# A transformer layer with routed experts: straight-line code in place of loops, a later send on GpSimd, another order on VectorE

**Profiler page.** How to read it: one execution, slowest core, us unless ns; L and a number is a source line. 1 busy time by engine, 2 the same in 40 slices (tenths; PEclk the granted TensorE clock), 3 DMA queues, 4 the chain that set the end, 5 groups by cost and what they waited for, 6 DMA issues and landing times.

```text
span 631.3 us, 14225 instructions
## 1 busy us (share of the span) xinstructions
PE 507.6 (80%) x4206; PEld 319.9 (51%) x4206; DVE 421.4 (67%) x880; ACT 408.7 (65%) x539; POOL 411.6 (65%) x464
## 2 busy tenths in 40 slices
PE   4698899889898996998999987788789878878600
PEld 2443344443443442443444436587778777878500
DVE  5678878778786786788689850456556554645453
ACT  2496697787984984887978842156564565455344
POOL 2199498698795795797898662545655454645544
PEclk9699899999997998999999996589999898988955
DMA  5666025044053053053161360222121112111172
GB/s 104 163 200 168 26 75 149 30 120 128 6 151 103 1 150 102 1 139 96 35 174 33 101 201 1 77 64 57 51 56 55 46 50 55 50 46 42 60 287 83
DMA packets 43911, 55.85 MB, mean 88 GB/s; under 512 B 8807, under 2 KB 30937, under 8 KB 43865
## 3 DMA queue, kind: packets, MB, share of 16 engines
q1 hardware_dynamic: 38993, 45.84, 26.0%
q0 software_dynamic: 4352, 9.02, 4.5%
q10 hardware_dynamic: 520, 0.36, 0.2%
HBM read 37.20 MB, written 18.00 MB: 87 GB/s over the span
## 4 chain that ended last, share of the span: by engine, by line
PE 42%; POOL 22%; issue 14%; DVE 8%; ACT 5%; DMA 4%; ACTq 3%; another core or an unknown queue 1%; POOLq 0%; SPq 0%; DVEq 0%
PE misc L548 8%; PE ang L693 8%; PE misc L702 7%; PE ang L493 4%; PE ang L480 4%; POOL feats L1215 4%; POOL qk_f L308 4%; DVE turns L931 3%; POOL expert_dram L1311 3%; POOL parts L312 2%; POOL parts L310 2%; ACTq L291 2%; PE misc L513 2%; PE ang L484 2%; POOL hot L1258 1%
## 5 line engine op out<-in xcount | busy, mean ns | idle before, releaser
L931 DVE TENSOR_SCALAR turns<-ang 128x1024 f16<-128x1024 f32 x128 | 155.4, 1219 | 62.2 <-PE ang L484 28.7
L753 ACT ACTIVATE feats<-ang 128x1024 f32<-128x1024 f32 x128 | 131.9, 1030 | 78.5 <-PE ang L493 58.9
L1215 POOL TENSOR_TENSOR feats<-feats 128x1024 f32<-128x1024 f32 x56 | 107.9, 1930 | 69.0 <-ACT feats L754 68.9
L754 ACT ACTIVATE feats<-ang 128x1024 f32<-128x1024 f32 x128 | 131.6, 1028 | 0.0
L1311 POOL DMA_INDIRECT expert_dram<-feats x72 | 70.9, 985 | 79.3 <-DVE feats L1162 52.3
L693 PE MATMUL ang<-feats 128*128 128x128 f32 x576 | 84.3, 293 | 29.9 <-ACT feats L822 18.1
L822 ACT ACTIVATE feats<-weights_mem 128x1156 f32 x72 | 82.9, 1153 | 22.7 <-DVE feats L1162 17.4
L939 DVE TENSOR_TENSOR feats<-feats 128x1024 f32<-128x1024 f32 x72 | 97.1, 1349 | 0.7 <-issue 0.6
L693 PEld LDWEIGHTS ang<-feats 128*128 128x128 f32 x576 | 75.6, 205 | 35.7 <-issue 32.6
L493 PE MATMUL ang<-turns,negi 128*128 128x512 f16 x256 | 78.7, 389 | 14.7 <-DVE turns L931 12.5
L1125 DVE TENSOR_TENSOR feats<-ang,feats 128x512 f32<-128x512 f32 x72 | 49.6, 689 | 56.2 <-PE ang L693 49.2
(11 more groups left out here) (152 smaller groups left out, 612.9 us busy)
## 6 DMA issues: line engine op xcount, KB each, us to landing
weights_mem<-parts_dram SPq DMA_DIRECT2D x192, 96.0 KB
parts_dram<-parts SPq DMA_DIRECT2D x16, 384.0 KB, 3.2
feats<-routed_dram SPq DMA_DIRECT2D x72, 65.5 KB
feats<-expert_dram SPq DMA_DIRECT2D x16, 256.0 KB, 5.4
x_all<-attn_x SPq DMA_DIRECT2D x8, 256.0 KB, 4.7
weights_mem<-ffn_W SPq DMA_DIRECT2D x8, 256.0 KB, 3.3
out<-feats SPq DMA_DIRECT2D x8, 256.0 KB, 2.0
x_in<-attn_x SPq DMA_DIRECT2D x7, 256.0 KB
```

The source lines that it names most:

```text
L753: act.activation(f[:, 0, :], a, ACT.Sin, scale=TWO_PI)
L754: act.activation(f[:, 1, :], a, ACT.Sin, scale=TWO_PI / 2).then_inc(s["sines"], 1)
L931: dve.tensor_scalar(turns[:, u % 2, :], ang[:, slot(ph, u), :], MAGIC, -MAGIC, ALU.add, ALU.add)\
L1215: pool.tensor_tensor(f, f, f, ALU.mult).then_inc(s["sq_p"], 1)
```

**Starting point.**

| what | before |
|---|---|
| median of 3 runs | 640.67 us (625.71 to 647.37) |
| the profiled execution: its own time, its span | 633.16 us, 631.3 us |
| busy: PE, DVE, ACT, POOL | 507.6, 421.4, 408.7, 411.6 us |
| 410 to 605 us, experts: PE, DVE, ACT, POOL busy | 153.8, 107.6, 106.0, 104.6 us |
| L1311, the send: mean of one, count | 985 ns, 72 |
| L1300, the addition, waited on by L840 from 50 to 600 us | 55.6 us in 50 waits |
| SyncE's DMA queue and other issues, in the chain of waits | issue 14% of the span |

**Task.**

```python
def attn(x):
    q, k, v = heads(x @ Wq.T + bq), heads(x @ Wk.T + bk), heads(x @ Wv.T + bv)
    fmap = lambda z: concat([cos(z @ proj / sqrt(8)), sin(z @ proj / sqrt(8))]) / sqrt(128)
    kv = einsum('blhm,blhd->bhmd', fmap(k), v)
    return einsum('blhm,bhmd->blhd', fmap(q), kv).reshape(x.shape) @ Wo.T + bo

def ffn(x):
    route_w = softmax(x @ Wr + br)                   # 8 experts
    routed = normalized(route_w * top2_mask(route_w))
    h = relu(einsum('bsd,edh->ebsh', x, W1) + b1)    # hidden 512
    return einsum('bse,ebsd->bsd', routed, einsum('ebsh,ehd->ebsd', h, W2) + b2)

x = layernorm(x + attn(x))
out = layernorm(x + ffn(x))
```

**Modification.** The loops of all engines become Python loops, so that the program is straight-line code and every semaphore wait and address is a constant. In the expert stage GpSimd sends tile j after the addition of tile j+3, not of tile j+1. VectorE evicts the transposes (`x_evac_tile`) before it works out where rows go (`targets`), not after.

```diff
+SEND_LAG = 3
-        def tile_steps(eng, steps):
+        def tile_steps(steps):
             last = N_TILES // UNROLL
-            steps(0, True, False)
-            with eng.Fori(1, last - 1) as i:
-                steps(i, False, False)
-            steps(last - 1, False, False)
-            steps(last, False, True)
+            for i in range(last + 1):
+                steps(i, i == 0, i == last)
-        def sequences(eng, body):
-            body(0, 0)
-            with eng.Fori(0, (BATCH - 2) // RING) as i:
-                for r in range(RING):
-                    body(i * RING + (r + 1), (r + 1) % RING)
-            body(BATCH - 1, (BATCH - 1) % RING)
+        def sequences(body):
+            for b in range(BATCH):
+                body(b, b % RING)
...
-            with sp.Fori(1, BATCH - 1) as b:
+            for b in range(1, BATCH - 1):
                 load_x(b + 1)
                 stack(b)
...
             def load_tile(i, r, row):
-                if not isinstance(i, int):
+                if i:
...
-            with sp.Fori(1, N_TILES // UNROLL) as i:
+            for i in range(1, N_TILES // UNROLL):
...
                         output(*back(i, r, 1))
                     if not tail:
+                        if not (r >= UNROLL - 2 and isinstance(i, int) and i == N_TILES // UNROLL - 1):
+                            x_evac_tile(*((i, r + 2) if r < UNROLL - 2 else (i + 1, r + 2 - UNROLL)))
                         if r == AHEAD:
                             targets(i, 1)
                         if r == AHEAD + QUAD and not (isinstance(i, int) and i == N_TILES // UNROLL - 1):
                             targets(i + 1, 0)
-                        if not (r >= UNROLL - 2 and isinstance(i, int) and i == N_TILES // UNROLL - 1):
-                            x_evac_tile(*((i, r + 2) if r < UNROLL - 2 else (i + 1, r + 2 - UNROLL)))
...
                         add_input(i, r)
-                    if not (head and r < 1) and not (tail and r > 0):
-                        j, q = back(i, r, 1)
+                    if not (head and r < SEND_LAG) and not (tail and r >= SEND_LAG):
+                        j, q = back(i, r, SEND_LAG)
                         hold(pool, "y_e", UNROLL, j, q + 1)
                         hold(pool, "y_at_ok", TOPK, j, q // QUAD + 1)
                         pool.indirect_dma_start(expert_dram, bass.IndirectOffsetOnAxis(y_at[:, q, :], 0),
```

More of the change, by code:

```diff
@@ L642, in _ @@
             pe.wait_ge(s["setup"], N_SETUP)
-            sequences(pe, body)
+            sequences(body)
             e = BATCH
@@ L720, in _ @@
             x_turn(0, 1)
-            tile_steps(pe, steps)
+            tile_steps(steps)
         @block.scalar
@@ L793, in body @@
                     sines(b, ph, u)
-            sequences(act, body)
+            sequences(body)
             out_evac(BATCH - 1)
@@ L849, in steps @@
                         scale_input(*back(i, r, 1))
-            tile_steps(act, steps)
+            tile_steps(steps)
             def final_norm(n):
@@ L1062, in body @@
                         v_evac(b + 1, 0)
-            sequences(dve, body)
+            sequences(body)
             e = BATCH
@@ L1182, in _ @@
             x_evac_tile(0, 1)
-            tile_steps(dve, steps)
+            tile_steps(steps)
             for n in range(BATCH):
@@ L1284, in send_rows @@
                                             rows_s[:, t, :], None).then_inc(s["scattered"], 16)
-            sequences(pool, body)
+            sequences(body)
             square(BATCH, -2)
@@ L1312, in steps @@
                                                 y_row[:, q, :], None).then_inc(y_sem[q], 16)
-            tile_steps(pool, steps)
+            tile_steps(steps)
             def scale_and_shift(n):
```

**Forecast.** ScalarE was taken to bound the expert stage at about 16.3 us a group, 17.1 us with the give-back, saving 22 us over 9 groups; loops in attention saved 10 us. 640.7 - 22 - 10 = 608.7, stated as 608 us, range 590 to 628.

**After the run.** New time over old: 0.8964, so faster.

The kernel with the change takes 566.38 us (median of 10 runs, 562.86 to 575.64) against 633.91 us for the kernel before (median of 10 runs). Executions of one kernel fall on two levels of time; the ratio, over those on the faster level alone, is 0.8964, with a 95% interval of 0.8925 to 0.9003. The profiled execution has a span of 568.5 us against 631.3 us. The forecast was 608 us, so the direction was right and the gain was about twice what I gave it.

The account below looks back on a forecast made before the run.

Parts of the forecast that it names:

- the border of a group loses 4.3 us: Expert stage: a group of 8 tiles takes 19.54 us against TensorE's 15.2 us, so 4.3 us are lost at each border.
- ScalarE would set 16.3 us a group: Expert stage with the later send: ScalarE's 8 x 1.66 + 3.0 us sets a group's time, above TensorE's 15.2 us.
- the whole 3.0 us: Expert stage, group border: time from the addition's end to the first weight copy, counted fully as ScalarE's cost per group.
- targets on VectorE would give back 0.8 us a group: Expert stage: targets wait for a send issued only a little before, losing an estimated 0.8 us of each group's gain.
- the rival: Expert stage: targets wait some 2 us each half group, 36 us in all; time near 640 us; 0.12 for within 2%.
- the loops cost 10 us in attention: Attention: two loop or fetch jolts, with constants for register waits, priced at a 10 us gain, called most uncertain.
- two pauses of 4.37 us: Attention: a pause of 4.37 us, put down to an unknown queue, taken as a loop or fetch jolt and counted twice.

**Why the prediction was half of the gain.**

The main cause of the outcome is one row of waits in the expert stage, which the change takes apart: GpSimd's addition stood behind its send, ScalarE's scaling and the weight copies behind the addition, and TensorE behind the copies. ScalarE's scalings waited 53.7 us for the addition before and 0.4 us after. The later send alone, in the kernel with all its loops, took the time from 624.5 to 587.1 us on one chip, and the expert stage from 181.9 to 145.5 us. Removing the loops (and moving the eviction) with the send one addition later as before took the time down as far, to 587.5 us, and the stage to 161.8 us. Both together took 566.5 us, which is less than the sum of the two gains, since the loops lengthen the same row: with them a send started 0.89 us after the end of the eviction that it waits for, without them 0.28 us. Of the loops' part 17.1 us belong to those over sequences in attention.

**That the border of a group loses 4.3 us because ScalarE's register loads stand behind GpSimd's addition: right.** With the loads left out and nothing else changed, the kernel before became 23.1 us shorter in the expert stage. The rest of what the later send gives, 13.3 us, fits what is lost in the tiles between the borders: without the loads eight tiles still took 17.4 us, against TensorE's 15.2 us, and each addition still started right behind a send.

**That ScalarE would set 16.3 us a group, more than TensorE's 15.2 us: wrong, and this is the step that failed.** I took 1.66 us from one weight copy to the next, eight times, and added the whole 3.0 us that lay between the last addition and the next weight copy. Both terms were too large. The 1.66 us, from 470.68 to 472.34 us, hold a computation of gates, which a group has twice. Without one, ScalarE took 1.37 us in the same trace, from a copy at 430.26 us to the next. The lines of that next copy and of the gates:

```profile
431.63 1.15 ACT L822 ACTIVATE feats<-weights_mem 128x1156 f32 x1
...
471.74 0.19 ACT L831 ACTIVATE feats<-feats 128x4 f32<-128x4 f32 x1
```

And the 3.0 us were mostly no work of the engine. The loads are done by its sequencer, which in the kernel before began them only when the scaling ahead of them had started. Where only the send was put later, the border left ScalarE idle for 2.08 us. After the whole change it left 1.07 us, since there the scaling no longer waits and the 2.3 us of loads lie under a weight copy and a scaling. By these numbers ScalarE needs 2 x 1.66 + 6 x 1.37 + 2.08 = 13.6 us a group with the send late and all loops kept, and 12.6 us after the change. Either is less than TensorE's 15.2 us, so TensorE sets the pace, hidden loads or not: after, it is busy for all of the 50 us from 410 to 460 us, and with the send alone put later it lost 0.4 us in all to weight copies. A group of 15.2 us instead of 19.54 us is 39 us over nine groups; 42.7 us were measured, since some groups of the kernel before took longer than 19.54 us (one took 22.6 us between its first weight copies). The Trainium skill, in "Perfetto Trace Analysis", section "DVE / Act Engine Instruction", says that an instruction with a semaphore wait is pushed into a wait queue and the sequencer goes on to the next one. The traces agree only in part: the loads ran under work that was already released, but began 0.43 us after the start of a scaling that had to wait (446.81, 447.24).

**That targets on VectorE would give back 0.8 us a group, and in the rival 36 us in all: neither.** No row stood behind either size. In the expert stage after, TensorE waits for VectorE once, for 1.8 us, ahead of its first expert matmul. The targets wait 0.5 us in all, and for no send. With the targets put ahead of the eviction again the stage took 139.4 us against 139.2 us, so there that part of the change is worth nothing measurable.

**That the loops cost 10 us in attention: too little, they cost 17 to 20 us.** The price was two pauses of 4.37 us, which left some 1.3 us for waits against registers. The two long periods, 47.33 and 48.05 us, were 10.1 us above the 42.66 us of the period before them, so the pauses were priced about right, without their cause being known. But the other periods became shorter too, 42.66 to 41.28 us and 43.62 to 41.73 us for two of them, and that is the term that was too small. The first expert matmul came 20.3 us earlier, and 17.1 us of the time came back when only the loops over sequences were put back. The Trainium skill, in "Runtime: NRT & Kernel Launch", section "Instruction fetch mechanics", says that a taken branch breaks the sequential prefetch of instructions, and that a target outside the pages at hand must be fetched before the engine goes on. The first long period holds the jump back of the compute engines and fits this, though no run shows a fetch to be what they waited for; the second, as long, holds none of theirs, and no run here shows what it waits for.

**What stays open.** In the pause of the second long period the trace names no releaser. Which of the loops' instructions delays a send is not shown. Also not tried was a lag of two, so that it isn't known how much of the three is needed.

**What to carry to other kernels.**

Take an engine's pace from a whole group and not from one pair of instructions, and see what lies between the two. When idle time ends with a register load or another act of the sequencer, ask whether that act could have run under work already issued, and whether the engine would have slack for it: if what blocks it is a wait, price the stage at the engines' own paces and not at pace plus gap. On an engine that runs in order, put work that others wait for ahead of work that only waits for others; three tiles were enough here. Two fixes that shorten the same row of waits don't add up: the later send was worth 36.4 us of the expert stage with loops and 22.6 us without.

**What the hardware showed that was not expected.**

The clock granted to TensorE differs between executions in the short stretch of the expert biases, with the same instructions ahead of it, and moves the first expert matmul by some 5 us. In the chain of waits, eight matmuls of the biases took 2.00 us after the change:

```profile
360.52 2.00 PE ang L661 x8
```

and in the same code with only the send put back to one addition later:

```profile
358.23 1.09 PE ang L661 x8
```

The granted clock was 0.61 from 358 to 375 us in the first, near the lower level (1.2 GHz), and 1.00 (2.4 GHz) from 354 to 363 us in the second. From GpSimd's last power instruction to the first expert matmul it took 33.0 us in the one and 28.5 us in the other; over all eight traces it is 28.1 to 28.5 us in four and 32.5 to 34.1 us in four. What TensorE did just before doesn't tell the two apart here. In the kernel before and in the one that only leaves out ScalarE's register loads, TensorE was busy for 3.67 of the 6 us up to 376 us; from 376 to 385 us the clock was 0.50 in the first and 1.00 in the second. Differences of up to 6 us between single traces of this kernel, in this stretch, are to be read with that in mind.
